# A gated delta-rule layer on eight cores: the 32x32 blocks of the triangular inverse regrouped by VectorE transposes instead of transfers through HBM, and solved in place

## The chip, the cores and the metric

The kernel runs on the 8 cores of one Trainium2 chip. Each core takes 2 of the 16 sequences and needs nothing from the others. The time is device microseconds of the slowest core. Before the change the median of three runs is 328.73 us (326.77 to 346.58).

## The reference

One layer of a network on an input of 16 sequences, 256 tokens and 128 channels, all in fp32. It is cut here to what matters:

```
x = x + attn(layernorm(x))
x = x + ffn(layernorm(x))

attn: q, k, v = silu(causal_conv4(x @ w_q)), ... ; q, k scaled to unit length per head (16 heads, 64 wide)
      v is 128 wide per head; beta = 2 sigmoid(x @ w_b); g = -exp(A_log) softplus(x @ w_a + dt_bias)
      per head, for every token t:
          S = S exp(g_t);  delta = (v_t - k_t S) beta_t;  S = S + k_t^T delta;  o_t = (q_t scale) S
      y = rmsnorm(o) * norm_w * silu(x @ w_g);  return y @ w_out
ffn:  8 experts of 176 hidden columns, the best 2 of them for each token, and a shared expert of 352
      y = sum_e weight_e (silu(x wg_e) * (x wu_e)) wd_e  +  (silu(x swg) * (x swu)) swd
```

The recurrence over tokens is computed in two parts of 128 tokens. Inside a part it is a triangular system: for each head, sequence and part, a 128x128 matrix I - N with N strictly upper triangular has to be inverted, which is what the change touches.

## The kernel before

**Units.** The 16 heads are worked on in 4 units of 4 heads (`UNITS`, `UH`). A unit has 4 heads, 2 sequences and 2 parts, so 16 matrices N of 128x128. They lie in the tile `nt`, token rows on the partitions. A pair of units (0 and 1, then 2 and 3) has 32 matrices.

**The inverse in three levels.** Each 128x128 matrix has four 32x32 blocks on its diagonal, so a pair of units has 32 x 4 = 128 of them, one for each partition. The step `solve.pair.j.k` (L1043 to L1060) inverts all 128 at once on VectorE: each partition holds one 32x32 block as a row of 1024 numbers, and for each j from 0 to 30 one instruction multiplies (k = 0, L1053) and one adds (k = 1, L1056) over (j + 1) x (31 - j) elements. That makes 62 instructions a pair, a chain in which each waits for the one before. TensorE then builds the 64x64 inverses (`Y32`, `TY`, `WY`) and the 128x128 ones (`Y64`, `W64`).

**The regrouping.** A block lies on 32 partitions in `nt` and has to come to one partition. Before the change this goes through HBM, on the SP queue: `sub_out` writes the blocks of a unit with four transfers into `sub_in` (it waits for VectorE's `kk.u.1`), `sub_in` reads them back as 128 rows of 1024, `sub_done` writes the solved rows and their transpose (which VectorE makes by a strided copy, L1064), and `blocks` reads both back with seven transfers a unit, into `tinv` and the diagonal blocks of `nt`. TensorE's `Y32` waits for two of the seven (`right_in`), `TY` and `WY` for the other five (`blocks_in`). In all these are 50 transfers. GpSimd's `set_units` writes the identity into the solve's tile for each pair.

**The order of the work** is written out by hand. `ORDER` has one list of steps for each engine, and each engine runs its list strictly in turn, so a step that waits holds all behind it. Behind each of TensorE's steps stands the PSUM bank that it fills (`Y32.2>4`). A step that fills a bank waits until the bank's last content has been read. On VectorE, the first pair's solve follows `conv.3.3`, and behind its last step come `vconv.1.2`, `sub_done.0`, `qk.1.0`, `vconv.1.3`, `qk.1.1`, `ktok.1`, `qk.2.0` and the second solve. Behind that come `sub_done.1`, `gating.0.0`, `qs.0` and `ks.1`. TensorE's list around `Y32` is `qk.1.1`, `ktok.1`, `qk.2.0`, `qk.2.1`, `vt.1.0`, `qk.3.0`, `vt.1.1`, `Y32.0`, `vt.1.2`, `Y32.1`. Of these `qk.2.0` needs the banks 3 and 6 that `qk.1.0` filled, and thus VectorE's `qk.1.0`.

**The feed-forward part.** In `up.h.i.j`, h is the part of the tokens, i = 0 the shared expert and i = 1 to 4 a pair of experts. For j = 0 and 1 the first 128 of the 176 hidden columns of one expert are multiplied. For j = 2 the last 64 columns of both experts of the pair are, by two matmuls of 64 columns each into two halves of the bank. An fp32 matmul shows as two MATMUL instructions in the trace. `down.h.i` multiplies for each of the two sequences first two full tiles (128 rows of weights), then two half tiles (64 rows).

**Helpers.** All matmuls go through `mm` (L452) and have that line in the profile. The DMA helper lines are L396 to L418 for the regrouping.

## Time and profile before

| what | value |
|---|---|
| median of three runs | 328.73 us |
| all three | 328.73, 326.77, 346.58 us |
| the profiled execution | 326.15 us |
| its span on the slowest core (core 4) | 324.4 us |
| spans of the eight cores | 314.2 to 324.4 us |
| PE busy | 279.5 us (86%) |
| DVE busy | 221.5 us (68%) |
| ACT busy | 195.2 us (60%) |
| POOL busy | 125.4 us (39%) |

The profile is of one execution, on its slowest core. PE is TensorE, PEld its weight load, DVE VectorE, ACT ScalarE, POOL GpSimd, SPq the queue of SyncE that issues transfers. A busy share is an average over stages. Which engine sets the pace in one stage is read from the timeline and the waits of that stage.

### The profile page before, as it was taken

The numbers are of one execution on the slowest core, as the hardware profiler recorded it, in microseconds if no ns is written. First come the engines' busy times: TensorE is split into PE (matmuls) and PEld (weight loads), VectorE is DVE, ScalarE is ACT, GpSimd is POOL, SyncE is SP. The second block draws the span as 40 slices with busy tenths as digits, with TensorE's granted clock in tenths as the row PEclk, the third lists the DMA queues.
The fourth block names the chain that finished last, engine by engine and source line by source line (L and its number), as shares of the span: only waits on it lengthen the run. The fifth ranks groups of instructions, "written<-read, shape, count | busy, mean of one in ns | idle before, by whom it ended". The sixth has DMA issues, their size and how long they took to land.

```text
span 324.4 us, 6585 instructions; the slowest of 8 cores (314.2 to 324.4 us)
## 1 busy us (share of the span) xinstructions
PE 279.5 (86%) x2458; PEld 205.3 (63%) x2458; DVE 221.5 (68%) x561; ACT 195.2 (60%) x412; POOL 125.4 (39%) x112
## 2 busy tenths in 40 slices
PE   7757689849653867799999999999998999999994
PEld 7322224524231434699899996787995988777772
DVE  2549978999999999998436555626353557647443
ACT  1549899996933523454255978988959456152220
POOL 4246599985849674310002121644234320000000
PEclk9979599987997889855579999999999999999999
DMA  5792000240000208600004720001200400000000
GB/s 99 153 293 44 1 2 0 35 97 0 0 0 3 32 12 238 93 2 3 2 0 148 120 92 0 2 2 40 77 0 2 114 0 3 0 2 1 15 4 16
DMA packets 36880, 14.20 MB, mean 44 GB/s; under 512 B 29584, under 2 KB 35056, under 8 KB 36592
## 3 DMA queue, kind: packets, MB, share of 16 engines
q1 hardware_dynamic: 36000, 13.41, 17.7%
q10 hardware_dynamic: 848, 0.36, 0.4%
q8 instruction: 20, 0.33, 0.4%
q14 instruction: 12, 0.10, 0.1%
HBM read 10.36 MB, written 3.41 MB: 42 GB/s over the span
## 4 chain that ended last, share of the span: by engine, by line
PE 51%; DVE 24%; issue 10%; DMA 5%; SPq 4%; POOL 4%; ACT 1%; DVEq 0%; POOLq 0%
PE bank L452 47%; DVE y L1053 5%; DVE y L1056 5%; DMA w_val<-in_L_attn_w_v 3%; DVE qkT L1002 3%; DVE vT L1002 3%; DVE nt L1036 2%; DVE kscale L1071 2%; PE bank L658 2%; SPq L418 2%; POOL vr L1299 1%; SPq L383 1%; POOL vT L1276 1%; DMA sub_out<-y 1%; DMA tinv<-sub_out 1%
## 5 line engine op out<-in xcount | busy, mean ns | idle before, releaser
L452 PE MATMUL bank<-xT,w_val 128*128 128x256 f32 (+3 forms) x108 | 37.1, 470 | 10.7 <-DVE nt L1036 5.3
L452 PE MATMUL bank<-xT,w_qk 128*128 128x256 f32 (+3 forms) x108 | 37.6, 484 | 3.1 <-DVE qkT L1002 1.8
L1276 POOL TENSOR_TENSOR vT<-vT,vr 128x510 f32<-128x510 f32 x16 | 22.1, 1381 | 26.2 <-DVE vT L1002 26.2
L1002 DVE SCALAR_TENSOR_TENSOR vT<-bank,taps_v,vT 128x508 f32<-128x508 f32 (+1 forms) x32 | 23.6, 743 | 11.7 <-ACT vT L799 11.2
L898 ACT ACTIVATE nt<-bank 128x256 f32<-128x256 f32 (+1 forms) x30 | 11.3, 385 | 32.0 <-PE bank L452 31.3
L1306 POOL TENSOR_TENSOR o_fac<-o_z,halves 128x8 f32<-128x8 f32 x8 | 13.1, 1640 | 43.1 <-DVE o_z L1109 42.9
L1120 DVE SCALAR_TENSOR_TENSOR vr<-vr,o_fac,sgate 128x128 f32<-128x128 f32 x64 | 17.5, 347 | 15.5 <-POOL o_fac L1306 15.5
L452 PEld LDWEIGHTS bank<-xT,w_val 128*128 128x128 f32 (+2 forms) x108 | 16.1, 178 | 18.2 <-DVE nt L1036 5.6
L1299 POOL TENSOR_TENSOR vr<-vr,m_tok 128x512 f32<-128x512 f32 x16 | 17.0, 1073 | 25.8 <-ACT vr L809 25.6
L452 PEld LDWEIGHTS bank<-qkT 64*128 64x128 f32 x256 | 18.1, 213 | 13.5 <-issue 13.2
L1276 POOL TENSOR_TENSOR qkT<-qkT,nt 128x510 f32<-128x510 f32 x16 | 20.3, 1271 | 16.3 <-DVE qkT L1002 16.3
L452 PEld LDWEIGHTS bank<-xT,w_qk 128*128 128x128 f32 (+2 forms) x108 | 15.1, 180 | 15.3 <-issue 9.3
L452 PE MATMUL bank<-qkT 64*128 64x128 f32 x256 | 21.3, 313 | 2.7 <-DVE eb L1077 1.5
L452 PE MATMUL bank<-gm,con 128*128 128x512 f32 x32 | 19.1, 680 | 4.2 <-POOL gm L1270 2.4
L797 ACT ACTIVATE vr<-bank,taps_v 128x512 f32<-128x512 f32 x16 | 11.1, 692 | 16.8 <-PE bank L452 16.8
L452 PE MATMUL bank<-w_gate,eb 128*128 128x128 f32 (+2 forms) x152 | 20.0, 302 | 1.2 <-DVE xin L1217 1.2
L874 ACT ACTIVATE eb<-vr 128x128 f32<-128x128 f32 x64 | 18.8, 302 | 2.8 <-DVE vr L1101 2.8
L452 PEld LDWEIGHTS bank<-w_gate,eb 128*128 128x128 f32 (+2 forms) x152 | 16.6, 188 | 5.6 <-issue 2.4
L1291 POOL TENSOR_TENSOR eb<-eb,neg_b 128x512 f32<-128x512 f32 x16 | 17.2, 1087 | 6.7 <-DVE neg_b L1028 6.7
L452 PE MATMUL bank<-tinv,nt 32*32 32x32 f32 (+1 forms) x384 | 17.9, 224 | 1.8 <-DMA tinv<-sub_out 1.8
L452 PEld LDWEIGHTS bank<-tinv,nt 32*32 32x32 f32 (+1 forms) x384 | 16.2, 138 | 4.9 <-issue 2.2
L1201 DVE TENSOR_TENSOR eb<-bank,nt 128x256 f32<-128x256 f32 (+1 forms) x30 | 12.7, 422 | 8.9 <-ACT nt L898 6.8
(161 smaller groups left out, 675.2 us busy)
## 6 DMA issues: line engine op xcount, KB each, us to landing
w_val<-in_L_attn_w_v SPq DMA_DIRECT2D x1, 1024.0 KB, 10.7
w_gate<-in_L_attn_w_g SPq DMA_DIRECT2D x1, 1024.0 KB, 9.9
sub_in<-nt SPq DMA_DIRECT2D x16, 64.0 KB, 2.1
sub_out<-y SPq DMA_DIRECT2D x2, 512.0 KB, 3.3
nt<-sub_out SPq DMA_DIRECT2D x16, 64.0 KB, 2.7
tinv<-sub_out SPq DMA_DIRECT2D x12, 64.0 KB, 2.6
w_qk<-in_L_ffn_wg SPq DMA_DIRECT2D x1, 704.0 KB, 4.6
w_val<-in_L_ffn_wu SPq DMA_DIRECT2D x1, 704.0 KB, 4.3
```

The lines of the kernel that those rows point to most:

```text
L452: return T.matmul(o, l, r, start=start, stop=stop)
L874: last = A.activation(eb[:, u, g, m, :], vr[:, u % 2, g, m, :], ACT.Square, accum_out=o_ssq[:, u, SEQS * part + seq, h:h + 1])
L898: A.activation(silu_of[0:rows_, m % 4, :], bank("up", h, i, j)[0:rows_, 0:HALF_TOKS], ACT.Silu).then_inc(up_silu, 1)
L1002: ins = V.scalar_tensor_tensor(out=dst[:, :, d:], in0=src[:, :, 0:SEQ - d], scalar=t[:, TAPS - 1 - d:TAPS - d], in1=dst[:, :, d:], op0=ALU ...
L1053: chain_mark(f"solve{pair}", V.tensor_tensor(prod, w[:, 0:rows_, j].unsqueeze(2).broadcast_to([P, rows_, cols]), n[:, j, j + 1:].unsqueeze ...
L1056: ins = V.tensor_tensor(w[:, 0:rows_, j + 1:], w[:, 0:rows_, j + 1:], prod, ALU.add)
L1120: last = V.scalar_tensor_tensor(out=v, in0=v, scalar=o_fac[:, u, SEQS * part + seq, h:h + 1], in1=sgate[:, u % 2, g, m, :], op0=ALU.mult, ...
L1201: V.tensor_tensor(z_of[0:rows_, h, i % 2, j, :], bank("up", h, i, j)[0:rows_, HALF_TOKS:], silu_of[0:rows_, m % 4, :], ALU.mult).then_inc( ...
L1276: G.tensor_tensor(dst[:, :, 1:], dst[:, :, 1:], src[:, :, 0:SEQ - 1], ALU.add).then_inc(done, 1)
L1291: G.tensor_tensor(e, e, over_cols(at_unit(neg_b, u, g // 2, g % 2), P), ALU.mult).then_inc(weighed, 1)
L1299: G.tensor_tensor(v, v, over_cols(at_unit(m_tok, u, part, par), DV), ALU.mult).then_inc(r_ready, 1)
L1306: G.tensor_tensor(of_part(o_fac[:, u], part), of_part(o_z[:, u], part), halves[:, 0, 0:SEQS], ALU.pow).then_inc(o_fac_ready, 1)
```

## The change

The 50 transfers of the regrouping and the two HBM tensors go. VectorE does the regrouping with its 32x32 transposes. `gather` (4 instructions a pair, each over 32 partitions and 1024 elements a partition) brings the diagonal blocks of `nt` to one block a partition. `solve` works in place on that tile, without the unit diagonal: it starts at j = 1 and has j x (31 - j) elements, 60 instructions a pair. GpSimd's `diagonal` writes the ones (one memset a pair, in place of two in `set_units`). `spread_right` (`right`, 2 instructions a pair, over 128 and 32 partitions) writes the transposed inverse into `tinv`, and `spread` (4 a pair) writes the inverse back into `nt`. The copy of `sub_done` goes. On VectorE's list, `gather` stands ahead of each solve, and `right` and `spread` stand where `sub_done` stood. All other steps keep their places. GpSimd's power instructions, written through a new helper, get a few waits on earlier instructions of the same engine.

In the feed-forward part the weights of `up` are laid out anew: first the 128-column tiles of the experts, then their 64-column ends side by side, so that j = 2 is one matmul of 128 columns. Each of the two loads is now three transfers. In `down` all full tiles come first, then all half tiles.

```
-                    pe.wait_ge(right_in[u % 2], 16 * 2 * (u // 2 + 1))
+                    pe.wait_ge(right_out, 2 * (u // 2 + 1))
...
-                    pe.wait_ge(blocks_in[u % 2], 16 * 5 * (u // 2 + 1))
+                    pe.wait_ge(inv_out, SUBS * (u // 2) + 2)
...
-                        elif j < 2:
-                            at = INTER * (2 * (i - 1) + j)
+                        else:
+                            at = UP_TAILS + P * (i - 1) if j == 2 else P * (2 * (i - 1) + j)
                             last = mm(to, w[:, at:at + P], tokens)
-                        else:
-                            for e in range(2):
-                                end = INTER * (2 * (i - 1) + e + 1)
-                                last = mm(to[HALF * e:HALF * (e + 1), :], w[:, end - HALF:end], tokens)
...
+                    for t in cols:
                         for e in range(2):
-                            mm(bank("down", h, i, e)[:, t], z[:, e, t], w_down[:, n, e, :], stop=False)
+                            mm(bank("down", h, i, e)[:, t], z[:, e, t], w_down[:, n, e, :], start=t is cols[0], stop=False)
+                    for t in cols:
                         for e in range(2):
                             r = slice(HALF * e, HALF * (e + 1))
-                            last = mm(bank("down", h, i, e)[:, t], z[r, 2, t], w_down[r, n, 2, :], start=False)
+                            last = mm(bank("down", h, i, e)[:, t], z[r, 2, t], w_down[r, n, 2, :], start=False, stop=t is cols[-1])
...
+                def gather(pair, k):
+                    if k == 0:
+                        await_read(dve, "kk", 2 * pair + 1, 1, 1)
+                        if pair:
+                            await_fill(dve, "proj", UNITS - 1, 3)
+                    r = slice(SUB * k, SUB * (k + 1))
+                    blocks = nt[r, 2 * pair:2 * pair + 2].rearrange("p u g m t -> p (u g m) t")[:, :, r]
+                    V.transpose(by_column(solving[pair])[r], blocks.rearrange("p n t -> p t n")).then_inc(gathered, 1)
...
                 def solve(pair, j, k):
+                    cols = SUB - 1 - j
+                    n = by_column(solving[pair])
+                    prod = solve_prod[:, 0:j * cols].rearrange("p (c r) -> p c r", r=j)
+                    if j == 1 and k == 0:
+                        dve.wait_ge(gathered, SUBS * (pair + 1))
                     chain_wait(f"solve{pair}")
                     if k == 0:
+                        ins = V.tensor_tensor(prod, n[:, j, 0:j].unsqueeze(1).broadcast_to([P, cols, j]),
+                                              n[:, j + 1:, j].unsqueeze(2).broadcast_to([P, cols, j]), ALU.mult)
                     else:
+                        ins = V.tensor_tensor(n[:, j + 1:, 0:j], n[:, j + 1:, 0:j], prod, ALU.add)
+                    chain_mark(f"solve{pair}", ins)
+
+                def spread_right(pair, k):
+                    chain_wait(f"solve{pair}")
+                    dve.wait_ge(unit_diagonal, pair + 1)
+                    if pair:
+                        await_fill(dve, "Y64", 1, 1)
+                    r, lo = ((slice(0, P), 0), (slice(SUB, HALF), SUB))[k]
+                    to = tinv[r].rearrange("p u i c -> p (u i) c")[:, :, lo:lo + SUB]
+                    V.transpose(to.rearrange("p n s -> p s n"), by_column(solving[pair])[r].rearrange("p t s -> p s t")).then_inc(right_out, 1)
+
+                def spread(pair, k):
+                    chain_wait(f"solve{pair}")
+                    dve.wait_ge(unit_diagonal, pair + 1)
+                    r = slice(SUB * k, SUB * (k + 1))
+                    blocks = nt[r, 2 * pair:2 * pair + 2].rearrange("p u g m t -> p (u g m) t")[:, :, r]
+                    V.transpose(blocks.rearrange("p n t -> p t n"), by_column(solving[pair])[r]).then_inc(inv_out, 1)
```

## Rows read from the trace of the kernel before

**Rows 1.** The cores: microseconds from first to last instruction, mean granted TensorE clock.

```profile
core 0: 316.5 us, clock 0.933
core 4: 324.4 us, clock 0.909
```

**Rows 2.** The page's 40 slices of 8.1 us: busy tenths, granted clock in tenths.

```profile
PE   7757689849653867799999999999998999999994
DVE  2549978999999999998436555626353557647443
PEclk9979599987997889855579999999999999999999
```

**Rows 3.** The chain that ended last: start, microseconds, what.

```profile
122.33 1.05 DVE y L1064
123.39 3.56 DMA sub_out<-y
...
132.19 3.45 DMA tinv<-sub_out
```

**Rows 4.** TensorE's timeline, 126 to 138: start, microseconds, instruction, [idle before, releaser].

```profile
126.07 1.16 PE L452 MATMUL bank<-qkT 64*128 64x128 f32 x16 [1.54 <-DVE eb L1077]
...
135.77 1.90 PE L452 MATMUL bank<-tinv,nt 32*32 32x32 f32 x64 [1.82 <-DMA tinv<-sub_out]
```

**Rows 5.** VectorE by shape: busy microseconds, mean ns | idle.

```profile
L1064 DVE COPY gm<-w_qk 128x1024 f32<-128x1024 f32 x1 | 1.1, 1076 | 0.0
L1053 DVE TENSOR_TENSOR gm<-w_qk 128x31 f32<-128x31 f32 x2 | 0.4, 192 | 0.0
L1053 DVE TENSOR_TENSOR gm<-w_qk 128x256 f32<-128x256 f32 x1 | 0.4, 425 | 0.0
```

**Rows 6.** VectorE's timeline, start of the first solve.

```profile
77.46 1.00 DVE L1053 TENSOR_TENSOR y<-y,state 128x112 f32<-128x112 f32 x1
78.49 1.22 DVE L1056 TENSOR_TENSOR y<-y 128x112 f32<-128x112 f32 x1
79.75 1.02 DVE L1053 TENSOR_TENSOR y<-y,state 128x135 f32<-128x135 f32 x1
80.81 0.30 DVE L1056 TENSOR_TENSOR y<-y 128x135 f32<-128x135 f32 x1
```

**Rows 7.** GpSimd's timeline at the same time and at the copy of L1064.

```profile
78.29 1.29 POOL L1276 TENSOR_TENSOR qkT<-qkT,nt 128x510 f32<-128x510 f32 x1
...
122.49 2.01 POOL L1276 TENSOR_TENSOR vT<-vT,vr 128x510 f32<-128x510 f32 x1 [1.57 <-DVE vT L1002]
```

**Rows 8.** VectorE's timeline around the end of the second solve.

```profile
158.54 1.29 DVE L1077 SCALAR_TENSOR_TENSOR eb<-bank,eb 128x512 f32<-128x512 f32 x2 [4.73 <-PE bank L452]
...
168.45 2.16 DVE L1101 SCALAR_TENSOR_TENSOR vr<-bank,neg_gamma,vr 128x128 f32<-128x128 f32 x8 [4.78 <-PE bank L452]
...
173.24 2.19 DVE L1120 SCALAR_TENSOR_TENSOR vr<-vr,o_fac,sgate 128x128 f32<-128x128 f32 x8 [0.31 <-POOL o_fac L1306]
```

**Rows 9.** TensorE's timeline: the step `turn.0.0`, and two steps without change of tile shape.

```profile
178.75 1.09 PE L658 MATMUL bank<-con,vr 128*128 128x128 f32 x8
...
246.19 1.16 PE L452 MATMUL bank<-state,qkT 64*128 64x128 f32 x16
...
254.00 1.95 PE L452 MATMUL bank<-vr,nt 128*128 128x128 f32 x16
```

**Rows 10.** TensorE's timeline near the end: `up.1.3.2`, `up.1.4.0`, `up.1.4.1`, `down.1.3`, `up.1.4.2`.

```profile
311.41 0.65 PE L452 MATMUL bank<-xT,w_qk 128*64 128x256 f32 x4
...
312.42 0.70 PE L452 MATMUL bank<-xT,w_qk 128*128 128x256 f32 x2
...
313.39 0.59 PE L452 MATMUL bank<-xT,w_qk 128*128 128x256 f32 x2
...
314.25 2.09 PE L452 MATMUL bank<-w_gate,eb 128*128 128x128 f32 x16
316.27 0.65 PE L452 MATMUL bank<-xT,w_qk 128*64 128x256 f32 x4
```

More of the change, by code:

```diff
@@ L145 @@
[L145 to L149 removed]
+        conv.3.3 gather.0.0 gather.0.1 gather.0.2 gather.0.3 solve.0.1.0 solve.0.1.1 solve.0.2.0 solve.0.2.1
@@ new lines @@
+        solve.0.23.0 solve.0.23.1 kk.2.1 solve.0.24.0 solve.0.24.1 solve.0.25.0 normsT.3 solve.0.25.1 solve.0.26.0
+        solve.0.26.1 solve.0.27.0 solve.0.27.1 vconv.1.0 solve.0.28.0 kk.3.0 solve.0.28.1 solve.0.29.0 vconv.1.1
+        solve.0.29.1 solve.0.30.0 kk.3.1 solve.0.30.1 vconv.1.2 right.0.0 right.0.1 spread.0.1 spread.0.3 spread.0.0
+        spread.0.2 qk.1.0 vconv.1.3 qk.1.1 ktok.1 qk.2.0 gather.1.0 gather.1.1 gather.1.2 gather.1.3 solve.1.1.0
+        solve.1.1.1 qk.2.1 solve.1.2.0 solve.1.2.1 solve.1.3.0 qk.3.0 solve.1.3.1 solve.1.4.0 solve.1.4.1
@@ new lines @@
+        solve.1.25.0 solve.1.25.1 solve.1.26.0 solve.1.26.1 solve.1.27.0 solve.1.27.1 solve.1.28.0 solve.1.28.1
+        solve.1.29.0 ks.0 ktok.2 solve.1.29.1 sums.0.0 solve.1.30.0 solve.1.30.1 right.1.0 right.1.1 spread.1.1
+        spread.1.3 spread.1.0 spread.1.2 gating.0.0 qs.0 ks.1 sums.0.1 attn.0.0 gating.0.1 sums.1.0 qs.1 vconv.2.0
+        attn.0.1 gating.1.0 sums.1.1 vconv.2.1 vconv.2.2 vconv.2.3 attn.1.0 gating.1.1 ktok.3 vconv.3.0 vconv.3.1
+        vconv.3.2 vconv.3.3 ks.2 attn.1.1 sums.2.0 gating.2.0 qs.2 sums.2.1 gating.2.1 ks.3 sums.3.0 attn.2.0
@@ L721, in down @@
                     n = (i - 1) % (EXPERTS // 2 + 1)
-                    for seq in range(SEQS):
-                        t = slice(P * seq, P * (seq + 1))
-                        if i == 0:
+                    cols = [slice(P * seq, P * (seq + 1)) for seq in range(SEQS)]
+                    if i == 0:
+                        for t in cols:
                             for j in range(3):
@@ L1221, in _ @@
                 mine = {"open": open_step, "ab": decay_args, "log_decays": log_decays, "conv": conv_qk, "vconv": conv_v, "normsT": norms,
-                        "kk": kk, "w_o": scale_w_o, "solve": solve, "sub_done": sub_done,
+                        "kk": kk, "w_o": scale_w_o, "gather": gather, "solve": solve, "right": spread_right, "spread": spread,
                         "qk": qk, "ktok": ktok_use, "ks": lambda u: from_state("ks", u, neg_gamma),
@@ L1240, in _, with diagonal @@
                 G.memset(tinv[0:SUB, :, :, SUB:HALF], 0.0).then_inc(t_zeroed, 1)
-                def set_units(pair):
-                    if pair:
-                        await_read(pool, "proj", UNITS - 1, 3)
-                    G.memset(sub_w[pair], 0.0).then_inc(units_set, 1)
-                    pool.wait_ge(units_set, 2 * pair + 1)
-                    G.memset(sub_w[pair].rearrange("p a b -> p (a b)")[:, 0:area:SUB + 1], 1.0).then_inc(units_set, 1)
+                def diagonal(pair):
+                    pool.wait_ge(gathered, SUBS * (pair + 1))
+                    G.memset(solving[pair][:, 0:area:SUB + 1], 1.0).then_inc(unit_diagonal, 1)
                 def gam():
@@ L1322, in hnorm @@
                     x_root(h + 2, slice(SEQS * h, SEQS * (h + 1)))
[L1324 removed]
+                mine = {"open": open_step, "hnorm": hnorm, "k_root": k_root, "o_root": o_root, "diagonal": diagonal, "gam": gam, "experts_in": experts_in, "decay": gm_step, "weigh": weigh, "conv_add": conv_add, "vconv_add": vconv_add, "vt": lengthen}
                 for what, *at in steps_of("gpsimd"):
```

185 lines of the change are left out of this document (71 added, 114 removed).

## The prediction

> **What bounds the kernel now.** The view of the cores comes first [rows 1]. The slowest core, core 4, takes 324.4 us, while core 0 does the same program in 316.5 us at a higher mean clock: 7.9 us of the result are TensorE's clock and not work. The 40 slices [rows 2] then show two regimes. From about 25 us to 135 us VectorE is full and TensorE has holes (digits 3 to 8). From about 138 us on TensorE is full nearly to the end, and VectorE is at 3 to 8 tenths. The clock row has its longest low stretch, three slices at 5 and one at 7 from 138 to 170 us, just where TensorE's dense work begins. So a microsecond added on VectorE ahead of 135 us moves the start of all the dense work of TensorE, and behind that a microsecond on VectorE costs only what exceeds its waits, while a microsecond off TensorE is won whole.
>
> Next, the seam between the regimes. The chain of waits [rows 3] goes through VectorE's last copy (122.33), the write to HBM of 3.56 us, the queue's issues and the read back of 3.45 us, and ends at 135.77. It looks as if the round trip through HBM cost 12.4 us (135.77 - 123.39). TensorE's own timeline says otherwise [rows 4]: in that time it does the `qk`, `gate` and `vt` steps that stand ahead of `Y32`, held by VectorE at 126.07 (idle 1.54, released by `eb`), and its idle time that ends with a transfer is 1.82 us. That is all that the removal of the transfers can give on this core.
>
> **The change, part by part.** The sum is made against the profiled execution, 326.15 us (its span of 324.4 and 1.75 around it). This lies 2.6 us below the median of 328.73 and 0.6 below the fastest of the three timed runs.
>
> *Gather, first pair.* Four transposes of 1024 elements a partition. The trace has no transpose. The nearest row is the strided copy of L1064, with the same 1024 elements: 1.08 us [rows 5]. From below, 1.0 us; from above, one pass to fill and one to drain at that rate, 2 x 1.08 = 2.15 us. I take 1.08, since the copy too reads with a stride and writes the same count. 4 x 1.08 = +4.3 us. All of it lies on the path, since VectorE has no idle time here.
>
> *Conflict with GpSimd.* At the start of the solve three instructions take 1.00, 1.22 and 1.02 us, while the next one, over the 135 elements of the third, takes 0.30 [rows 6]. GpSimd's two-input additions run beside them [rows 7]. The excess over an undisturbed 0.29 is 3.24 - 3 x 0.29 = 2.4 us. Four transposes will now stand in that place. If they do not conflict, 2.4 us go. If they conflict as the copy did, nothing goes, because GpSimd's addition at 122.49 was stretched to 2.01 from 1.29 while the copy ran [rows 7]. I take the middle, -1.2 us, and keep 0 and -2.4 for the range. The Trainium skill's page "SBUF — State Buffer", section "Who interferes with whom", says that a VectorE instruction with at most one SBUF input outside the two-port modes doesn't contend with GpSimd. By that rule the term would be -2.4, and the sum 1.2 us lower.
>
> *Solve.* Two instructions fewer (j = 0: 2 x 0.19), and for each other j two instructions over 31 - j elements fewer, 2 x 465 = 930 elements. From 31 to 256 elements an instruction grows by 425 - 192 = 233 ns, 1.04 ns an element [rows 5]. So 0.38 + 0.97, about -1.4 us a pair.
>
> *Right and spread.* Six transposes, 6 x 1.08 = 6.5, less the copy's 1.08: +5.4 us. `qk.1.0`, `qk.1.1`, `ktok.1` and `qk.2.0` are queued behind them on VectorE. TensorE's `qk.2.0` waits for the first of these and stands ahead of `Y32`, so the data of `Y32` are ready early and do not help.
>
> *Sum at the seam.* 4.3 - 1.2 - 1.4 + 5.4 = +7.1 us on VectorE, and TensorE's steps ahead of `Y32` move by as much. The wait for the transfer goes, -1.8. TensorE's dense work starts +5.3 us later.
>
> *Second pair.* Gather and the shorter solve add 4.3 - 1.4 = +2.9 us. They are covered on core 4 by VectorE's two waits for TensorE, 4.73 and 4.78 us [rows 8]. Without that cover they would cost the 2.9. `right` and `spread` stand behind the second wait, ahead of `gating.0.0`, and add 5.4. Gating now runs from 173.24 to 175.43 [rows 8], and TensorE's `turn.0.0` starts at 178.75 [rows 9]: 3.3 us of slack. 5.4 - 3.3 = +2.1 us on the path. `qs.0` and `ks.1` follow gating with waits of their own and catch up. The new wait of `right.1.0` for `Y64.1.1` is met, as `ks.0`, which VectorE takes earlier in its list, follows it on TensorE.
>
> *GpSimd and SP.* `set_units` goes, `diagonal` costs one short memset, and it waits for `gather` where `k_root.0` stands ahead of it: nothing is queued behind it that anybody waits for at once. The added waits of the powers are on its own finished work: nothing. SP has only loads now. The weights of `up` take three transfers in place of two, tens of microseconds ahead of their use: nothing, unless they slipped by that much.
>
> *Up.* Before, the step j = 2 takes 312.42 - 311.41 = 1.01 us, the full step behind it 0.97, and a full step behind a full one 314.25 - 313.39 = 0.86 [rows 10]. So a change of tile shape costs 0.11 us, and j = 2 as a full tile saves 0.15. Eight such steps: -1.2. Five of them are followed by a full step that no longer changes shape: -0.5.
>
> *Down.* 2.02 us now (314.25 to 316.27). From steps without change of shape, a full tile of 128 columns is 1.95/8 = 0.244 us and a half one 1.16/8 = 0.145 [rows 9]. Four of each are 1.55, and four changes of shape at 0.11 make 1.99, which agrees. After the change there are two changes of shape: 1.77. So -0.25 us, eight times: -2.0.
>
> *Total.* +5.3 + 2.1 - 1.7 - 2.0 = **+3.7 us**. On the profiled execution that is 329.9, on the median 332.4. I forecast 331 us, between the two, since one of the three timed runs is far off and the median of two usual ones is near 327.5.
>
> **The rivals.**
>
> *Transposes at twice the copy's time* (slower). Place: the ten transposes a pair. At 2.15 us gather costs 8.6 and the spreads 12.9 - 1.1 = 11.8, the seam moves by 8.6 - 1.2 - 1.4 + 11.8 - 1.8 = +16.0. In the second pair gather's +7.2 is under the 9.5 us of waits, and 11.8 - 3.3 = +8.5 are not. With -3.7 in the tail: +20.8, 347 us. It decides from about 1.4 us an instruction, where the sum passes 2%. For it: fp32 blocks that cross partitions, strides of 512 bytes, no row of its own. Against it: the copy, with a stride as well, takes 1.05 ns an element and shows no such doubling. The Trainium skill's page "VectorE: DVE Perf Modes", section "The three transpose paths", gives 311 ns for a 128x128 bf16 transpose; taken as eight such for 1024 columns, an instruction would be an estimated 2.5 us. Chance 0.12.
>
> *Waits that pass from VectorE to TensorE* (slower). On a core whose clock is high in the first dense stretch, VectorE has little of core 4's 9.5 us of waits, so gather's +2.9 in the second pair is not covered and delays `ks.0`, and with it `y.0.1`. Then +2.9 more, and the clock's low stretch may come once more, since TensorE has 7 us more of holes ahead of it. At core 4's half clock, 8 us more: 331 + 2.9 + 5 = 339 us. Chance 0.16, with the parts between.
>
> *A luckier clock* (faster). Core 4 is 7.9 us behind core 0 for its clock alone. If a later and more sudden start of the dense work spares every core the longer low stretch, the slowest comes to 326.15 - 7.9 + 3.7 = 322 us, and with transposes that do not conflict 320 us. For it: only one core of the two shown is so low. Against it: eight cores draw, and the slowest counts. Chance 0.12.
>
> **How the numbers follow.** What a measurement of this kernel can tell from no change is about 2%: below 322.2 or above 335.3 us. The forecast, 0.60, has its own range from 325 (conflict gone, no stall at `turn.0.0`) to 335. Its bulk is "same". The faster rival has 0.12, of which 0.10 is below 322.2. The two slower ones have 0.28, of which 0.26 above 335.3. Faster 0.10, same 0.64, slower 0.26. The range to hold 8 in 10 is 322 to 343 us: below it lies half of the faster rival, above it the full price of the slow transposes.
>
> **What would show it.** The groups by shape must show the 20 transposes near 1.08 us each. The first one should start near 76 us, the last solve step near 124, `qk.1.0` on VectorE near 130, and `Y32.0` near 139, with no wait for a transfer. In TensorE's timeline `turn.0.0` should have an idle time of about 2 us released by VectorE's `vr`. In the tail `down` should take 1.77 us and the j = 2 steps 0.86. The forecast is wrong if a transpose is over 1.4 us, if TensorE waits for VectorE by more than 4 us between 145 and 200 us, or if the tail from the second `hT` fill on is not shorter by 3 us or so.

## The result, and the profile after

The changed kernel takes 343.3 us against 327.8 us before (medians of four runs each). The ratio is **1.042, with a 95% interval of 1.033 to 1.051**: slower by 4%. Two of the four runs of the changed kernel and one of the four before were disturbed by a low clock of one die; the ratio leaves them out, so it is smaller than the quotient of the medians. A second measurement of the unchanged changed kernel (further down) gives 1.046 [1.033, 1.060]. Its profile is the one read here.

The forecast was 331 us, which its text called "same" (within 2%). It did not come about. What came about is the mechanism of its first rival, the transposes at about twice the copy's time, at some two thirds of the cost that the rival had: 4.2% are 14 us of 327.8, and it had 20.8.

First VectorE's timeline of the kernel after (start us, us, engine, line, operation, count, in brackets the idle time ahead of it and what ended it).

```profile
77.23 7.93 DVE L1019 STREAM_TRANSPOSE state<-nt 32x1024 f32<-32x1024 f32 x4
...
126.89 4.43 DVE L1044 STREAM_TRANSPOSE tinv<-state 128x1024 f32<-128x1024 f32 x2
131.22 7.62 DVE L1052 STREAM_TRANSPOSE nt<-state 32x1024 f32<-32x1024 f32 x4
138.87 0.24 DVE L1059 TENSOR_SCALAR kscale<-eb 128x4 f32<-128x4 f32 x2
139.15 1.29 DVE L1065 SCALAR_TENSOR_TENSOR eb<-bank,eb 128x512 f32<-128x512 f32 x2
...
184.87 2.16 DVE L1089 SCALAR_TENSOR_TENSOR vr<-bank,neg_gamma,vr 128x128 f32<-128x128 f32 x8 [4.81 <-PE bank L422]
...
188.24 4.03 DVE L1044 STREAM_TRANSPOSE tinv<-w_qk 128x1024 f32<-128x1024 f32 x2
192.18 7.74 DVE L1052 STREAM_TRANSPOSE nt<-w_qk 32x1024 f32<-32x1024 f32 x4
199.95 2.19 DVE L1108 SCALAR_TENSOR_TENSOR vr<-vr,o_fac,sgate 128x128 f32<-128x128 f32 x8
```

Read the second column. Four transposes of the gather take 7.93 us with the gaps between them, so 1.98 us each, and not the 1.08 us of the copy in [rows 5]. `right` takes 4.43 us for two, `spread` 7.62 us for four. Together with the second gather (145.05 us, four in 7.85 us) the 20 transposes hold VectorE for 39.6 us. Before `eb` at 139.15 there are 12 us in which VectorE does nothing but transpose. What TensorE makes of that stands in its timeline:

```profile
140.58 2.08 PE L422 MATMUL bank<-qkT 64*128 64x128 f32 x16 [12.04 <-DVE eb L1065]
...
148.31 1.20 PE L422 MATMUL bank<-tinv,nt 32*32 32x32 f32 x64
...
154.04 1.12 PE L521 MATMUL bank<-con,vT 128*128 128x128 f32 x4 [2.81 <-DVE eb L1065]
...
201.24 2.14 PE L629 MATMUL bank<-con,vr 128*128 128x128 f32 x8 [6.00 <-DVE vr L1108]
...
334.37 0.59 PE L422 MATMUL bank<-xT,w_qk 128*128 128x256 f32 x2
...
335.23 1.70 PE L422 MATMUL bank<-w_gate,eb 128*128 128x128 f32 x16
336.86 0.70 PE L422 MATMUL bank<-xT,w_qk 128*128 128x256 f32 x2
```

There are three waits for VectorE: 12.04 us ahead of `qk.2.0` (1.54 in [rows 4]), 2.81 us ahead of `vt.1.3`, and 6.00 us ahead of `turn.0.0` (none in [rows 9]). No wait for a transfer is left at this seam. The last lines are the feed-forward part. `down.1.3` takes 1.63 us (336.86 - 335.23) where it took 2.02 in [rows 10].

The page's slices show the same. A slice is 8.6 us here. In [rows 2] TensorE's 16th to 18th slices are 7, 7 and 9. Now they are 0, 6 and 6 (129 to 155 us), which are the two first waits, and VectorE stays full for longer.

```profile
PE   6767689848625860669999669999999999999994
DVE  1549978999999999999965975473454264867653
PEclk9969899989966896585558969999999999999999
```

**Where the time went.** The slowest core here is core 7 with 344.6 us; in the profile of before it was core 4 with 324.4 us. The table follows both from stage to stage.

| event | before, us | after, us | later by |
| --- | --- | --- | --- |
| first gather or solve step on VectorE | 75.94 | 77.23 | 1.3 |
| last step of the first solve ended | 122.33 | 126.89 | 4.6 |
| `eb` of `qk.1.0` on VectorE | 124.63 | 139.15 | 14.5 |
| `Y32.0` on TensorE | 132.17 | 148.31 | 16.1 |
| `vt.1.3` on TensorE | 137.60 | 154.04 | 16.4 |
| `turn.0.0` on TensorE | 178.75 | 201.24 | 22.5 |
| first `up` step | 267.79 | 292.97 | 25.2 |
| last `down` step | 318.51 | 339.13 | 20.6 |
| span | 324.4 | 344.6 | 20.2 |

The first 1.3 us lie ahead of the first changed step of VectorE and TensorE, and what made them is not shown. From the start of the gather to `eb` the table has +13.2 us. It is made of +7.9 (gather), -4.7 (solve), -1.05 (the copy that is gone), +12.05 (`right` and `spread`) and -1.1 (`kscale`, 1.32 us before, stretched by GpSimd beside it, 0.24 after). Then +1.6 up to `Y32.0`: after its hole of 12 us TensorE does `qk.2.0` in 2.08 us where [rows 4] has 1.16 (granted clock 0.59 from 140.5 to 146.5 us). The transfer's wait of 1.8 us goes, 2.8 us of waiting for `qk.2.1` come, and `Y32.1` takes 1.20 us in place of 1.90: +0.3 together. At `turn.0.0` 6.0 are added, behind it 2.7, and the feed-forward part gives back 4.6.

The 2.7 behind `turn.0.0` are clock. The windows around that wait (from:to, length, then busy time and instructions of TensorE, its weight loads, VectorE, ScalarE and GpSimd, granted clock, DMA share, GB/s):

```profile
195.00:201.00 6.00, 0.23 (x6) 0.00 (x0) 5.91 (x7) 0.60 (x1) 0.00 (x0) 0.92 0.00 0
201.00:207.00 6.00, 5.76 (x28) 5.24 (x30) 3.21 (x13) 4.18 (x20) 0.00 (x0) 0.51 0.68 161
```

and of before:

```profile
178.00:184.00 6.00, 6.00 (x122) 5.55 (x119) 3.23 (x13) 5.05 (x22) 0.00 (x0) 1.00 0.71 112
```

TensorE stood still for 6 us and then ran at a granted clock of 0.51, the level of 1.2 GHz. Before, the same work (178 to 184 us, no stall ahead of it) had 1.00. Experiments 3 and 11 say more on this low clock.

This one pair of profiles differs by more than the comparison of the runs: 0.042 x 327.8 are 14 us. The profiled execution of after (346.5 us) lies 4.4 us above the median of its five runs, and the one of before 1.6 below the median of its four. The table tells where the time goes, and the ratio how much it is.

### The profile page after: what moved, and what is told of

It is laid out like the page before. It is cut to its first block, busy times and chain, and to the rows that moved or that the text cites. A ratio compares the mean times of both kernels' runs of the same rounds, so it can differ in the third digit from the quotient of the medians.

```text
span 345.6 us, 6505 instructions; the slowest of 8 cores (333.4 to 345.6 us)
## 1 busy us (share of the span) xinstructions
PE 279.6 (81%) x2426; PEld 209.3 (61%) x2426; DVE 250.1 (72%) x575; ACT 195.4 (57%) x412; POOL 121.6 (35%) x110
## 4 chain that ended last, share of the span: by engine, by line
PE 44%; DVE 33%; issue 12%; POOL 4%; DMA 4%; SPq 2%; ACT 1%; DVEq 0%; POOLq 0%
PE bank L422 40%; DVE solve_prod L1030 4%; DVE state L1033 4%; DMA w_val<-in_L_attn_w_v 4%; DVE nt L1052 3%; DVE qkT L970 3%; DVE vT L970 3%; DVE state L1019 2%; DVE w_qk L1019 2%; DVE kscale L1059 2%; DVE nt L1004 2%; PE bank L629 2%; DVE eb L1065 1%; DVE tinv L1044 1%; POOL vr L1296 1%
## 5 line engine op out<-in xcount | busy, mean ns | idle before, releaser
L422 PE MATMUL bank<-xT,w_val 128*128 128x256 f32 (+2 forms) x92 | 38.6, 503 | 9.8 <-DMA w_val<-in_L_attn_w_v 5.7
L422 PE MATMUL bank<-xT,w_qk 128*128 128x256 f32 (+2 forms) x92 | 36.4, 485 | 2.5 <-DVE qkT L970 1.2
L422 PE MATMUL bank<-qkT 64*128 64x128 f32 x256 | 21.6, 315 | 13.2 <-DVE eb L1065 12.0
L422 PEld LDWEIGHTS bank<-xT,w_val 128*128 128x128 f32 (+1 forms) x92 | 17.3, 199 | 16.8 <-DMA w_val<-in_L_attn_w_v 6.5
L1273 POOL TENSOR_TENSOR qkT<-qkT,nt 128x510 f32<-128x510 f32 x16 | 20.4, 1275 | 19.4 <-DVE qkT L970 19.4
L422 PEld LDWEIGHTS bank<-xT,w_qk 128*128 128x128 f32 (+1 forms) x92 | 16.4, 196 | 12.8 <-issue 7.0
L422 PE MATMUL bank<-gm,con 128*128 128x512 f32 x32 | 18.3, 656 | 4.7 <-POOL gm L1267 1.8
L521 PE MATMUL bank<-con,vT 128*128 128x128 f32 x64 | 11.2, 309 | 12.0 <-DVE z_qk L988 8.6
L422 PE MATMUL bank<-w_gate,xT 128*128 128x512 f32 x32 | 18.6, 669 | 1.3 <-DVE vT L970 1.3
L1267 POOL TENSOR_TENSOR gm<-con,g_tok 128x512 f32<-128x512 f32 x16 | 16.7, 1049 | 6.3 <-PE bank L422 6.2
L773 ACT ACTIVATE vT<-vT 128x1024 f32<-128x1024 f32 x8 | 8.3, 1052 | 18.1 <-POOL vT L1273 18.1
L422 PE MATMUL bank<-vr,eb 128*128 128x128 f32 x128 | 18.5, 306 | 0.0
## 6 DMA issues: line engine op xcount, KB each, us to landing
w_gate<-in_L_attn_w_g SPq DMA_DIRECT2D x1, 1024.0 KB, 10.3
```

The lines of the kernel that those rows point to most:

```text
L422: return T.matmul(o, l, r, start=start, stop=stop)
L1267: G.tensor_tensor(by_pair(gm[:, (n - 1) % 2]), le_mask.unsqueeze(1).unsqueeze(1).broadcast_to([P, SEQS, 2, P]), over_cols(at_unit(g_tok, u ...
L1273: G.tensor_tensor(dst[:, :, 1:], dst[:, :, 1:], src[:, :, 0:SEQ - 1], ALU.add).then_inc(done, 1)
```

## The experiments

Three questions were asked. Is the price of a transpose really the cause? Why is it 1.98 us and not 1.08? And which parts of the change pay?

**1. The feed-forward part alone** on the kernel before.

```diff
-HID = EXPERTS * INTER + SHARED
+UP_TAILS = EXPERTS * P
+UP_SHARED = UP_TAILS + EXPERTS * HALF
+UP_COLS = UP_SHARED + SHARED
...
 (load_up, up: as in the change; sub_in, sub_out, solve, blocks: as before)
```

> The kernel before with only the feed-forward part of the change: 64-column ends of the up weights side by side, one matmul of 128 columns for j = 2, and in down all full tiles ahead of all half tiles. The profile of the changed kernel has down at 1.63 us (2.02 before) and j = 2 at 0.86 (1.01 before), and from the first up step to the last down step 46.2 us in place of 50.7. Theory: the tail is TensorE's alone and the regrouping has nothing to do with it, so this part gives its 4.6 us whole: about 323 us, ratio 0.986. Rival: the tail is shorter in the changed kernel only because VectorE's and ScalarE's work came later or earlier; then less than 2 us.

Measured: 320.1 us, ratio **0.986 [0.981, 0.991]**. This part makes the kernel faster by 1.4%, or 4.6 us of 327, and the 4.6 us that the tail gives back in the table are the same number. The rest of the change, the regrouping of the blocks with the solve in place, therefore costs about 5.6%.

**2. The same transposes, at other places** in VectorE's list: `qk.1.0`, `qk.1.1`, `ktok.1` and `qk.2.0` go ahead of `right.0`, `qk.2.1` and `qk.3.0` go between its spreads, and the spreads of the second pair go behind `gating.0.0` and `ks.1`.

```diff
-vconv.1.2 right.0.0 right.0.1 spread.0.1 spread.0.3 spread.0.0 spread.0.2 qk.1.0 vconv.1.3 qk.1.1 ktok.1 qk.2.0
-gather.1.0 gather.1.1 gather.1.2 gather.1.3 solve.1.1.0 solve.1.1.1 qk.2.1 ...
+vconv.1.2 qk.1.0 vconv.1.3 qk.1.1 ktok.1 qk.2.0
+right.0.0 right.0.1 qk.2.1 spread.0.1 spread.0.3 qk.3.0 spread.0.0 spread.0.2
+gather.1.0 gather.1.1 gather.1.2 gather.1.3 solve.1.1.0 solve.1.1.1 ...
...
-right.1.0 right.1.1 spread.1.1 spread.1.3 spread.1.0 spread.1.2 gating.0.0 qs.0 ks.1 sums.0.1 attn.0.0 gating.0.1 sums.1.0
+right.1.0 right.1.1 gating.0.0 qs.0 ks.1 sums.0.1 spread.1.1 spread.1.3 attn.0.0 gating.0.1 sums.1.0
+spread.1.0 spread.1.2
```

> The changed kernel with only VectorE's order altered: qk.1.0 to qk.2.0 ahead of right.0 and spread.0, qk.2.1 and qk.3.0 between and behind them ahead of gather.1; in the second pair right.1 ahead of gating.0.0, the four spread.1 behind ks.1. The changed kernel shows TensorE idle 11.0 us for eb ahead of qk.2.0, 3.2 us for eb ahead of vt.1.3 and 6.0 us for vr ahead of turn.0.0. Theory (the place in the list costs, not only the instructions): most of the 3.2 and 4 us of the 6.0 go, and of the 11.0 some 6 come back, because the transposes then stand beside TensorE's qk, gate and vt steps: 327 to 333 us, against 341. Rival (VectorE's total is the bound, wherever the 39 us of transposes stand): 338 us or more.

Measured: 336.5 us, 1.036 [1.034, 1.038]. `Y32.0` starts at 137.96 us, 10 us earlier than in the changed kernel, and still little is won. TensorE's timeline shows where the time is now:

```profile
137.96 1.20 PE L424 MATMUL bank<-tinv,nt 32*32 32x32 f32 x64 [2.88 <-DVE tinv L1046]
...
174.18 1.96 PE L424 MATMUL bank<-nt,y 64*64 64x64 f32 x16 [6.35 <-DVE eb L1067]
```

The wait of 12 us has become 2.9 us at `Y32.0` and 6.3 us for `qk.3.1`, whose VectorE part stands behind the second gather and most of the second solve. In its waits VectorE has none from the first gather on until 188 us, so its work there is one list with no room. A step that is taken forward puts the others back. By the ratios this order won 0.6% of the 4.2, but the two intervals overlap.

**3. Copies in the place of the transposes.** All 20 become copies with the same operands, so the blocks are moved without being transposed.

```diff
-V.transpose(by_column(solving[pair])[r], blocks.rearrange("p n t -> p t n"))
+V.tensor_copy(by_column(solving[pair])[r], blocks.rearrange("p n t -> p t n"))
 (and the same in spread_right and spread)
```

> The changed kernel with each of the 20 transposes replaced by a copy with the same access patterns, which does not transpose the blocks. The recorded forecast took a transpose at the copy's 1.08 us. Theory (the one term that was mis-sized is the duration of a transpose): 20 instructions at 1.0 to 1.1 us, and the time comes to the forecast's 329 to 332 us. Rival (the waits behind the moved steps weigh more than the durations): it stays over 336 us.

Measured: 328.1 us, **1.011 [1.004, 1.019]**. This is what the forecast had for the whole change (+3.7 us of 326, 1.1%). TensorE's two waits in its timeline:

```profile
136.60 2.08 PE L422 MATMUL bank<-qkT 64*128 64x128 f32 x16 [7.57 <-DVE eb L1065]
...
183.68 0.63 PE L629 MATMUL bank<-con,vr 128*128 128x128 f32 x4 [1.94 <-DVE vr L1108]
```

The groups by shape (busy us, mean ns | idle):

```profile
L1019 DVE COPY state<-nt 32x1024 f32<-32x1024 f32 x4 | 6.6, 1652 | 0.1
L1052 DVE COPY nt<-state 32x1024 f32<-32x1024 f32 x4 | 4.1, 1021 | 0.1
L1052 DVE COPY nt<-w_qk 32x1024 f32<-32x1024 f32 x4 | 4.2, 1053 | 0.1
```

The copies take 1.02 and 1.05 us where nothing runs beside them, and 1.65 in the first gather, where GpSimd does; over all 20 the mean is 1.26. TensorE waits 7.6 us ahead of `qk.2.0` in place of 12.0, and 1.9 + 0.4 in place of 6.0 ahead of `turn.0.0`, close to the +2.1 that the prediction had for that place. So the price of the operation is what failed, and it alone makes the difference between the forecast's time and a clear loss. The other terms are near, though partly by errors that cancel: from the start of the gather to `eb` it is +8.5 us here (135.17 - 78.01 against 124.63 - 75.94) where +7.1 were forecast, and the feed-forward part gives back 4.6 us where 3.7 were. From here to the changed kernel the time grows by 3.0%, 10 us, for 13.9 us more of busy VectorE (in the groups by shape, 39.2 us of transposes against 25.3 of copies). The copies do not pay either: 1.011 against the 0.986 of experiment 1 leaves 2.5% for a regrouping on VectorE at the copy's price, and the price of the transposes adds 3.1%.

**4. The price of a transpose by itself.** Eleven VectorE instructions at the end of the changed kernel, one after the other, with nothing beside them.

```diff
+q = slice(0, SUB)
+link(V.transpose(dst[q], src[q]))                    # and of 512 and 256 columns, and 128 partitions
+link(V.transpose(block_of, strided))                 # reads every 128th element, writes adjoining ones
+link(V.tensor_copy(block_of, strided))
+link(V.transpose(probe16[q, 1, :], probe16[q, 0, :]))  # bf16
```

> The changed kernel with 11 VectorE instructions put behind its last one, each after the one before, on data that is no longer needed: fp32 transposes over 32 partitions of 1024 contiguous elements (twice), 512, 256; over 128 partitions of 1024; one of 1024 with gather's stride of 128 elements; copies with the same stride and contiguous; bf16 transposes of 1024 and 512. Theory A (four-byte elements pass at half rate): the contiguous fp32 transposes take about 1.95 us for 1024, as gather's do, and the bf16 one 1.1. Theory B (the stride costs): contiguous fp32 takes 1.1 and only the strided one 1.95. Theory C (32 partitions or a fixed cost): 512 elements take much more than half of 1024.

VectorE's timeline of this kernel, near its end:

```profile
341.80 1.22 DVE L1223 STREAM_TRANSPOSE qkT<-qkT 32x1024 f32<-32x1024 f32 x1
...
344.32 0.70 DVE L1225 STREAM_TRANSPOSE qkT<-qkT 32x512 f32<-32x512 f32 x1
...
345.52 1.25 DVE L1227 STREAM_TRANSPOSE qkT<-qkT 128x1024 f32<-128x1024 f32 x1
346.80 1.89 DVE L1230 STREAM_TRANSPOSE qkT<-qkT 32x1024 f32<-32x1024 f32 x1
348.72 1.01 DVE L1231 COPY qkT<-qkT 32x1024 f32<-32x1024 f32 x1
349.77 0.68 DVE L1232 COPY qkT<-qkT 32x1024 f32<-32x1024 f32 x1
...
351.21 1.23 DVE L1234 STREAM_TRANSPOSE probe<-probe 32x1024 bf16<-32x1024 bf16 x1
```

A transpose of adjoining elements takes 1.22 us and one of 512 columns 0.70, so 1.02 ns a column and 0.18 fixed. Neither the width of the data (bf16: 1.23) nor the partitions (128: 1.25) matter. The same instruction that reads with the stride of the real gather takes 1.89 us, while the copy with that very stride takes 1.01 (0.68 for adjoining elements, L1232). The stride thus adds 0.67 us to the transpose and 0.33 to the copy, and the 1.9 us need both, the transpose and the stride. This also says that the copy's 1.08 us, the row that the forecast took, already had a price of its own stride in it, since adjoining elements are copied in 0.68.

**5. Gather by transposes, way back through HBM**, and **6. spread by transposes, way there through HBM.** Both contain experiment 1 and solve in place. In both one of the two transposes is missing, so the blocks come back to each other's places. The instructions on them are unchanged.

```diff
 (5) -sub_out.0 sub_out.1 sub_in.0 sub_out.2 sub_out.3 sub_done.0 sub_in.1 blocks.0
     +sub_done.0 blocks.0
     -conv.3.3 solve.0.1.0
     +conv.3.3 gather.0.0 gather.0.1 gather.0.2 gather.0.3 solve.0.1.0
 (6) -vconv.1.2 sub_done.0 qk.1.0
     +vconv.1.2 right.0.0 right.0.1 spread.0.1 spread.0.3 spread.0.0 spread.0.2 qk.1.0
```

> e1_tail (the kernel before with the feed-forward part) with gather alone done by the four transposes a pair, the solve in place, and the way back still through HBM. Measured so far: the feed-forward part alone 0.986 of the kernel before, the whole change 1.042, so the regrouping costs about 18 us. In the changed kernel the first gather takes 7.9 us and the first solve behind it is 4.7 us shorter, 1.4 of which is the smaller count and the rest conflicts with GpSimd that now fall beside the transposes. Theory (the cost is what VectorE spends ahead of the seam): +7.9 - 3.3 - 1.4 = +3 us at the seam, and up to 6 us in the second pair where VectorE has few waits: 4 to 8 us above e1_tail, ratio 0.998 to 1.01. Rival (gather, being first, carries most of the 18 us): ratio 1.02 or more.

> e1_tail with gather still through HBM, the solve in place, and right and spread done by the six transposes a pair in their places of the changed kernel. In the changed kernel the six take 12.1 us a pair where a copy of 1.0 us stood; TensorE stands idle 11.0 us behind the first six and 6.0 us behind the second. Theory: +11.0 at the seam less 1.4 for the solve and 2 for the wait for transfers that goes, and 6 at turn.0.0: 10 to 15 us above e1_tail, ratio 1.017 to 1.035, more than gather's part. Rival: under 8 us, if gather carries more.

**7. Solve in place alone**: both ways through HBM, and experiment 1.

```diff
-for m, t in ((0, sub_w[pair]), (1, sub_t[pair])):
+for m, t in ((0, sub_n[pair]), (1, sub_t[pair])):
...
-conv.3.3 solve.0.0.0 solve.0.0.1
+conv.3.3
```

> e1_tail with the solve in place (60 instructions and 992 elements a pair fewer in each of multiply and add, one short memset in place of two) and both ways of the regrouping through HBM: what is left of the change when the transposes are taken out. Theory: 1.4 us less on VectorE ahead of the seam come through whole, since TensorE's qk steps and the transfers both follow VectorE: ratio 0.980 to 0.984, the fastest version. Rival: the transfers back (TensorE idle 1.8 to 3.4 us for them) hide it: ratio 0.986, as e1_tail.

Measured: with the gather 324.4 us, 0.997 [0.991, 1.004]; with the spread 334.9 us, 1.026 [1.008, 1.044]; in place alone 319.5 us, **0.984 [0.979, 0.988]**, the fastest kernel of this study, though its interval overlaps that of experiment 1. The waits of TensorE with the spread alone (released by, us in total, times, longest):

```profile
PE bank L440 <- DVE eb L1073: 11.5, 1, 11.5
PE bank L647 <- DVE vr L1116: 6.0, 1, 6.0
```

Those are the two large waits of the changed kernel, from the spreads alone. The gather alone makes one large wait, 4.0 us at `vt.1.3`. With the solve in place and both ways through HBM the transfers still cost what [rows 4] showed:

```profile
PE bank L458 <- DMA tinv<-sub_out: 2.1, 1, 2.1
```

The parts add up: -1.4% (feed-forward), -0.25 (in place), +1.4 (gather, 0.9974 - 0.9835), +4.3 (spreads, 1.0262 - 0.9835) make +4.0%, with 1.042 and 1.046 measured for the whole. The interval of the spreads is wide (1.8% to each side), so the sum is no fine test, but they cost more than the gather.

**8. Which stride.** Thirteen instructions at the end of the changed kernel: transposes of 32x1024 fp32 that read every 1st, 2nd, 4th, ... 128th element (32 of them, the same ones for each of the 32 rows of a block), then some that write so.

```diff
+def read_by(k):
+    return wide[q, 0:SUB * k].rearrange("p (n k) -> p n k", k=k)[:, :, 0].unsqueeze(1).broadcast_to([SUB, SUB, SUB])
+link(V.transpose(block_of, read_by(1)))      # 2, 4, 8, 16, 32, 64, 128
+link(V.transpose(even, block_of))            # writes every 4th, 32nd, 128th; then both sides
+link(V.tensor_copy(strided, ...))            # the copy, both sides strided
```

> The changed kernel with 13 VectorE instructions put behind its last one, each after the one before, over 32 partitions of 1024 fp32 elements. e4_probe: 1.22 us contiguous, 1.89 with gather's read stride of 128 elements, a copy with that stride 1.01. Here the read stride between neighbouring elements is 1, 2, 4, 8, 16, 32, 64, 128; then the write stride 4, 32, 128; then both strided; then a copy with both strided. Theory: a transpose fetches more than one element of a row at a time and loses that above some stride, so the time steps up from 1.2 to 1.9 at a small stride (2 or 4 elements) and stays; write strides cost the same 0.7. Rival: the time grows with the stride, bank by bank, up to 128.

VectorE's timeline:

```profile
343.26 1.22 DVE L1226 STREAM_TRANSPOSE qkT<-qkT 32x1024 f32<-32x1024 f32 x1
344.52 1.23 DVE L1227 STREAM_TRANSPOSE qkT<-qkT 32x1024 f32<-32x1024 f32 x1
345.79 1.97 DVE L1228 STREAM_TRANSPOSE qkT<-qkT 32x1024 f32<-32x1024 f32 x1
...
355.60 1.89 DVE L1233 STREAM_TRANSPOSE qkT<-qkT 32x1024 f32<-32x1024 f32 x1
357.52 1.97 DVE L1235 STREAM_TRANSPOSE qkT<-qkT 32x1024 f32<-32x1024 f32 x1
...
363.37 2.16 DVE L1240 STREAM_TRANSPOSE qkT<-qkT 32x1024 f32<-32x1024 f32 x1
365.56 1.17 DVE L1241 COPY qkT<-qkT 32x1024 f32<-32x1024 f32 x1
```

The lines are the read strides of 1, 2, 4 and 128 elements, the write stride of 4, both sides strided, and the copy with both sides strided. It is a step and no slope: 1.23 us at 8 bytes, 1.97 at 16 bytes, and from there no more up to 512 bytes (1.89 to 2.00). From 16 bytes on the side doesn't matter (1.88 to 1.97 for the three write strides). Both sides together make 2.16, which is what `right` takes in the first pair (2.17 and 2.23; in the second 1.99 and 2.01), and one side is what gather and `spread` take (1.88 to 1.96). The copy takes 1.17 with both sides strided, 1.01 with one and 0.68 with none.

The Trainium skill's page "SBUF — State Buffer", section "Door 1: The DMA port swizzle (why `[64,N]` ≈ `[32,N]`)", says that SBUF has lines of 16 bytes and that full bandwidth takes at least two accesses to one line. The transposes agree: a stride of 8 bytes leaves two fp32 elements to a line, one of 16 bytes a single one, and the step lies between. For the copy only 512 bytes were run (1.01 us against 0.68 when the elements adjoin), so whether it has such a step is not shown.

**9. The changed kernel again**, on the chip of the two runs that follow, **10. `qk.2.1` ahead of the second gather**, and **11. the second pair's spreads behind `gating.0.0`**, each alone.

```diff
 (10) -qk.2.0 gather.1.0 gather.1.1 gather.1.2 gather.1.3 solve.1.1.0 solve.1.1.1 qk.2.1
      +qk.2.0 qk.2.1 gather.1.0 gather.1.1 gather.1.2 gather.1.3 solve.1.1.0 solve.1.1.1
 (11) -right.1.1 spread.1.1 spread.1.3 spread.1.0 spread.1.2 gating.0.0 qs.0 ks.1 sums.0.1
      +right.1.1 gating.0.0 qs.0 ks.1 sums.0.1 spread.1.1 spread.1.3 spread.1.0 spread.1.2
```

> The changed kernel once more, unaltered, on the same chip as the two runs beside it, for a profile to set beside the other experiments. The ratio should be 1.03 to 1.05. By addition of what was measured apart (feed-forward part and solve in place 0.9835, gather through transposes 0.9974 - 0.9835 = 0.014 more, right and spread 1.0262 - 0.9835 = 0.043 more) it is 1.040. If the two directions shared a cover or got in each other's way, it would be off by over 0.01.

> The changed kernel with one step of VectorE's list moved: qk.2.1 stands ahead of the second pair's gather instead of behind it and the first two solve instructions. The changed kernel shows TensorE idle 3.2 us ahead of vt.1.3 for just this step, and the recorded forecast had not seen it. Theory (it is a stall on the path): the 3.2 us go, 3 us under after_again. Rival (VectorE's total up to the gating is the bound, as e2_moved's 336.5 us suggests, where TensorE's idle time came back as 6.35 us ahead of W64 for qk.3.1): under 1 us.

> The changed kernel with the second pair's four spread instructions moved behind gating.0.0, qs.0, ks.1 and sums.0.1; right.1 stays. The changed kernel shows TensorE idle 6.0 us ahead of turn.0.0, for VectorE's gating; the four instructions take 7.7 us. WY.2 and TY.2, which need two of them, stand behind attn.0.0 and y.1.1 on TensorE. Theory: the 6.0 us shrink to nothing and 2 to 3 us come back at WY.2, so 3 to 4 us under after_again. Rival: the same 6 us come back whole at WY.2.

Measured: 342.0 us, 1.046 [1.033, 1.060]; with `qk.2.1` ahead 342.4 us, 1.048 [1.035, 1.061]; with the spreads behind 338.4 us, 1.035 [1.024, 1.047]. In the first of the two, TensorE's wait ahead of `vt.1.3` is gone and another has come further on, for `qk.3.0`:

```profile
157.45 1.97 PE L421 MATMUL bank<-tinv,nt 64*64 64x64 f32 x16 [3.48 <-DVE eb L1064]
...
195.20 2.14 PE L628 MATMUL bank<-con,vr 128*128 128x128 f32 x8 [6.21 <-DVE vr L1107]
```

So the end of the unforeseen wait at `vt.1.3` won nothing that can be measured. `qk.3.0` stood right behind it for the same gather. In the other, `turn.0.0` starts without a wait, and what follows shows 1.4 us of idle time:

```profile
190.35 1.09 PE L629 MATMUL bank<-con,vr 128*128 128x128 f32 x8
...
200.65 1.11 PE L422 MATMUL bank<-nt,y 32*32 32x32 f32 x59 [1.43 <-issue]
```

These 1.4 us have no releaser in the trace, but the spreads now start at 196.61 us, and the two of them that this step (`WY.2`) needs are done at about 200.5. `turn.0.0` takes 1.09 us in place of 2.14. The low clock is not gone, though, it has moved. The clock rows of the pages (slices of 8.4, 8.4 and 8.1 us) for this kernel, for experiment 2, which has the same 1.4 us of idle time at the same step, and for experiment 3:

```profile
PEclk9679599987996779576579995999999999999999
PEclk9589599998987599855965995999999999999999
PEclk9968789997977599678599999999999999999998
```

In the first two the 25th slice has 5: the granted clock is 0.50 (1.2 GHz) from 202 to 208 us here, and from 201.5 to 207.5 in experiment 2, right behind the 1.4 us. In experiment 3, with 1.9 and 0.4 us of waits ahead of `turn.0.0`, it stays at 1.00. So a low stretch of some 6 us followed idle times of 6.0 and of 1.4 us here and did not follow 2.3 us there; what decides it is not shown. What this order takes away is 4.6 us of waiting (6.0 less 1.4), and not the low clock. The medians differ by 3.6 us, and the two intervals overlap, so the size is uncertain.

## Why the prediction was wrong, step by step

**The step that failed is the price of a transpose**, in "Gather, first pair": "I take 1.08, since the copy too reads with a stride and writes the same count." It measures 1.88 to 2.23 us, at most 4% above the stated upper bound of 2.15. The row taken was the nearest in its count, and it had a stride, but it was of another operation, and the reason given ("with a stride") was just what costs the transpose more than the copy (0.67 us against 0.33 in experiment 4). The bound from above was about right as to size. Its mechanism (fill, then drain) does not fit: adjoining elements pass at 1.02 ns each, which leaves no room for a second pass. The Trainium skill's page "Vector Engine (DVE) Microarchitecture Reference", section "3.8 The reshape front-end and per-opcode configuration", says that the transpose is pipelined to one element a cycle and lane. The probe agrees for adjoining elements, and does not for these (1.89).

The bounds were 1.0 and 2.15, and a value near the lower was taken for the sake of one row. As a choice, that put 0.88 of the chance (all but the first rival's 0.12) on a price that no row showed. The upper end of the range, 343 us, lies below the 347 us that the text had for the slow transposes at their full price. The median of 343.3 lies at that end, and the two runs that the ratio uses, 340.5 and 340.8, just inside it. That the time stayed so near the range is owed to the width given to the two slower rivals and to a full price that was reckoned too high, and not to the forecast's own mechanism.

**The conflict with GpSimd** was a smaller miss, to the other side. The text took the middle, -1.2 us, between 0 and -2.4. The solve of the first pair, together with the work that lies in it, fell from 46.4 to 41.7 us, 4.7 in all. 1.4 are the smaller count, so 3.3 are conflicts gone. Counted one by one, 18 instructions of that solve were stretched before, by 0.7 to 1.0 us each, and 14 after. The text had counted the first three [rows 6]; a fourth stands at 82.23 us (1.06 us where 0.34 is usual). GpSimd's timeline after, beside the gather of four transposes:

```profile
77.62 1.04 POOL L1267 TENSOR_TENSOR gm<-con,g_tok 128x512 f32<-128x512 f32 x1 [4.95 <-PE bank L422]
78.62 1.26 POOL L1273 TENSOR_TENSOR qkT<-qkT,nt 128x510 f32<-128x510 f32 x1
```

and in experiment 3, beside the four copies:

```profile
78.15 1.80 POOL L1267 TENSOR_TENSOR gm<-con,g_tok 128x512 f32<-128x512 f32 x1 [4.71 <-PE bank L422]
79.91 2.07 POOL L1273 TENSOR_TENSOR qkT<-qkT,nt 128x510 f32<-128x510 f32 x1
```

The same two additions take 1.04 and 1.26 us beside transposes, and 1.80 and 2.07 beside copies. These transposes did not conflict with it. The row that the text set against -2.4 [rows 7] was of a copy, the same error as with the price. By the rule of the Trainium skill's page "SBUF — State Buffer", section "Who interferes with whom", the term was -2.4, and that was the better value.

**The solve** (-1.4 a pair): nothing speaks against it and no run shows it alone. The in-place kernel is 0.25% (0.8 us) faster than experiment 1, which is inside the uncertainty.

**The seam**: +7.1 on VectorE was forecast, and +13.2 measured. With 1.98 in the place of 1.08 for ten transposes the forecast is +16.1, less 2.1 for conflicts and 1.1 for `kscale`, which was not foreseen, is 12.9.

**The transfers** (-1.8): right. The wait is gone, and TensorE had no other for them here. The chain of waits, which made 12.4 us of them, would have misled. In experiment 7, where they stay, it is 2.1 us.

**The second pair**: its gather should have been covered by VectorE's waits. The wait of 4.81 us ahead of `ks.0` is there as in [rows 8], but of the one of 4.73 only 1.58 us are left (at 174.99 us), and TensorE waits 2.81 us for `qk.2.1`, which stands in the list behind the gather. The text looked for what hides the gather only at the end of the solve, and not at the step behind it. Experiment 10 shows that the cost was no fault of that one step.

**`turn.0.0`**: the place and the mechanism were right, and with the cheap copies of experiment 3 the wait is 2.3 us where 2.1 were forecast. At the real price the rival had 8.5, and 6.0 came. From `ks.0` to `gating.0.0` VectorE now takes 15.08 us (199.95 - 184.87) where [rows 8] has 4.79, so 10.3 more and not 11.8. And `turn.0.0` starts 1.29 us after the first instruction of gating (201.24 - 199.95). It doesn't wait for all of it, so the slack was 178.75 - 173.24 - 1.29 = 4.2 us and not 3.3. 10.3 less 4.2 is 6.1. The sum had no term for the clock after the stall: 0.51 for the next 6 us, +2.7 on the stretch. (The second rival had reckoned with one more low stretch, at the start of the dense work.) The third rival, a luckier clock, did not come. The later start of the dense work won nothing: the granted clock is 0.50 from 152.5 to 182.5 us, where before it was 0.50 from 138 to 162.

**The feed-forward part**: -3.7 was forecast, -4.6 measured, and -4.6 in experiment 1. The term that was mis-sized is `down`: 1.63 us and not 1.77. The step is shorter than four full and four half tiles at their prices with two changes of shape between them. The trace doesn't show why; the 0.86 of a full `up` step is as forecast (335.23 - 334.37).

**The rival** "transposes at twice the copy's time" had the mechanism right and the size too high: +20.8 us, where the ratio gives 14. That the spans of the two profiles differ by 20.2 is no confirmation, since this pair differs by more than the runs do. Its terms were off each way: 18.9 us for the first pair's transposes less the copy and not 20.4, the conflicts, 6.0 and not 8.5 at `turn.0.0`, and on the other side the wait at `vt.1.3` and the clock. Its chance of 0.12 was too small. It had in its favour "fp32 blocks that cross partitions, strides of 512 bytes, no row of its own", and the stride was the cause. Its point of decision, 1.4 us an instruction, holds only from the forecast's 331 us (4.3 us up to 335.3, at 16 us of time for each us of price, are 0.27 us above 1.08). From the sum's own +3.7 us, 2% is passed at 1.26. Experiment 3, with 1.26 us on the mean and 1.1%, lies on the side of the 1.4.

## What to carry to other kernels

An operation that the trace doesn't show has no price, however near the row of another operation seems. If the answer hangs on it, the chance belongs on both ends, and ten instructions at the end of a kernel settle it. With VectorE's transposes let both sides have adjoining elements (or fp32 at most every second one), and put no group of them between a TensorE step and the result that it waits for. Look for the gain of a removed transfer in the idle time of the engine that reads it and not in the length of the chain, and try the parts of a change alone: here 1.4% lay in the layout of the weights and was covered by a loss four times as large.

## What the runs showed of the hardware that was not expected

- A transpose of 32x1024 elements takes 1.22 us for adjoining elements, 1.23 with every second, 1.97 with every fourth and 1.89 with every 128th, on the read or the write side, and 2.16 with both. A copy takes 0.68 us for adjoining elements, 1.01 with every 128th on one side and 1.17 with both sides strided.
- The width of the data makes no difference to it: bf16 1.23, fp32 1.22.
- VectorE's transposes leave GpSimd's two-input additions at 1.04 and 1.26 us. Strided copies stretch them to 1.80 and 2.07, and are themselves stretched from 1.05 to 1.65.
- After an idle time of 6.0 us TensorE was granted 0.51 of its clock for the next 6 us, and after one of 12.0 us it had 0.59 in the next 6 us, and a step of 1.16 us took 2.08. In two other orders 1.4 us of idle time were followed by 0.50 for 6 us, while 2.3 us in experiment 3 were followed by 1.00. A stall can cost more than its length, and a shorter one need not be spared it.
